# The front of a macaron network kernel: normalisation split into single-tile steps and moved between engines, the side work given places of its own, and the second net's first chunks set among the last of the first net

**Trace summary.** One profiled execution on the slowest core, in us unless ns is written; L12 is line 12 of the kernel. 1 busy time (PEld: TensorE's weight loads), 2 busy tenths in 40 slices (PEclk: granted clock), 3 DMA queues, 4 the chain that ended last, 5 costly groups with the idle time before them and its releaser, 6 DMA issues.

```text
span 1774.2 us, 32744 instructions
## 1 busy us (share of the span) xinstructions
PE 1429.4 (81%) x9906; PEld 1083.5 (61%) x9906; DVE 1026.7 (58%) x2701; ACT 831.9 (47%) x1417; POOL 692.0 (39%) x1275
## 2 busy tenths in 40 slices
PE   5999977527995368999999999999999884329991
PEld 4777765427995145666666666666666553319991
DVE  3676664331223655778777777887777774422224
ACT  3433322103553234667666666666666652105550
POOL 5887678863553122222211122222121001745551
PEclk9999998758998568999999999999999996559996
DMA  6600000006774301111111100111110000136774
GB/s 197 280 1 1 1 13 25 27 29 188 226 230 144 107 30 51 39 46 44 44 44 44 35 24 30 44 44 44 44 44 16 16 1 10 52 103 212 226 224 147
DMA packets 94846, 138.85 MB, mean 78 GB/s; under 512 B 13955, under 2 KB 71819, under 8 KB 92706
## 3 DMA queue, kind: packets, MB, share of 16 engines
q1 hardware_dynamic: 84050, 120.32, 21.5%
q0 software_dynamic: 9088, 16.88, 2.7%
q10 hardware_dynamic: 1616, 0.53, 0.1%
HBM read 88.71 MB, written 50.79 MB: 79 GB/s over the span
## 4 chain that ended last, share of the span: by engine, by line
PE 47%; DVE 6%; ACT 4%; issue 3%; DMA 3%; POOL 3%; SPq 0%; ACTq 0%; POOLq 0%; DVEq 0%
PE banks L1158 11%; PE banks L1173 11%; PE banks L1133 11%; PE banks L663 4%; PE banks L673 4%; POOL sorted L595 3%; ACT work L1268 3%; PE banks L1180 2%; DVE x L861 2%; PE banks L1139 2%; DVE m_rec L1394 1%; PE banks L1198 1%; DMA shared<-mixed 1%; DVE m_own L1394 1%; ACT q_rec L1263 1%
## 5 line engine op out<-in xcount | busy, mean ns | idle before, releaser
L1268 ACT ACTIVATE work<-banks 128x1024 f32<-128x1024 f32 x384 | 377.7, 1024 | 99.6 <-PE banks L1158 98.7
L1394 DVE TENSOR_REDUCE m_rec<-banks 128x2 fp32r<-128x512 f32 x512 | 335.0, 684 | 74.3 <-PE banks L1133 73.2
L1363 POOL TENSOR_SCALAR parts<-shared,headmask 96x256 fp32r<-96x256 f32 x256 | 117.5, 475 | 463.5 <-PE banks L1139 346.0
L706 ACT ACTIVATE work<-banks,work 128x256 f32<-128x256 f32 x312 | 147.7, 473 | 203.2 <-PE banks L663 203.2
L1133 PE MATMUL banks<-wide,q_rec 96*128 96x512 f32 x512 | 227.9, 453 | 5.3 <-DVE m_rec L1394 4.6
L602 POOL DMA_INDIRECT mixed<-shared,row_index x156 | 153.3, 983 | 168.2 <-DVE shared L836 140.6
L1394 DVE TENSOR_REDUCE m_own<-banks 128x2 fp32r<-128x512 f32 x256 | 170.0, 686 | 49.2 <-PE banks L1133 48.7
L673 PEld LDWEIGHTS banks<-work 128*128 128x128 f32 x1248 | 187.6, 192 | 15.8
L663 PE MATMUL banks<-xn,work 128*128 128x256 f32 x624 | 189.2, 388 | 0.0
L673 PE MATMUL banks<-work 128*128 128x128 f32 x1248 | 188.7, 275 | 0.0
L1158 PE MATMUL banks<-q_rec,wide 128*128 128x256 f32 x1024 | 176.7, 295 | 10.4 <-ACT q_rec L1263 6.5
(11 more groups left out here) (252 smaller groups left out, 2403.4 us busy)
## 6 DMA issues: line engine op xcount, KB each, us to landing
work<-in_experts SPq DMA_DIRECT2D x78, 578.0 KB, 4.0
sorted<-shared SPq DMA_DIRECT2D x16, 1032.0 KB, 17.0
xb<-sorted SPq DMA_DIRECT2D x78, 129.0 KB
shared<-mixed SPq DMA_DIRECT2D x16, 512.0 KB, 3.9
shared<-draft_k SPq DMA_DIRECT2D x48, 128.0 KB, 2.6
shared<-draft_q SPq DMA_DIRECT2D x48, 128.0 KB, 2.6
shared<-draft_rq SPq DMA_DIRECT2D x48, 128.0 KB, 2.6
draft_k<-splits SPq DMA_DIRECT2D x16, 256.0 KB, 2.0
```

Source lines behind the costliest of these rows:

```text
L706: nc.scalar.activation(b.h[:, n % 2, m, :], bank[:, m, 0:SLOTS], ACT.Gelu, bias=b.wb[:, n % DEPTH, 1024 + m:1025 + m]).then_inc(s["z_gelu" ...
L1268: nc.scalar.activation(b.p[:, k.slot("unit", P_SLOTS), :].rearrange("p (a n) -> p a n", a=2), bank[:, st:st + 2, :], ACT.Exp, scale=SCALE) ...
L1363: ins = nc.gpsimd.tensor_scalar(b.k_own[0:QK, 4 * g + h, :], b.k_parts[:, g, 0:SEQ], b.headmask[0:QK, h:h + 1], 1.0, ALU.mult, ALU.mult)
L1394: nc.vector.reduce_max(cols[:, t, at:at + 2 * step:step], src.rearrange("p (a n) -> p a n", a=2), AX.X).then_inc(s["s_free"], 1)
```

**Timings so far.**

| what | before |
|---|---|
| median of three runs | 1777.93 us |
| profiled execution, its span | 1776.04 us, 1774.2 us |
| busy: TensorE (PE), VectorE (DVE), ScalarE (ACT), GpSimd (POOL) | 1429.4, 1026.7, 831.9, 692.0 us |
| GpSimd, rows of one tile for routing (L445), 128x256 | 32 times, mean 1221 ns |
| GpSimd, normalising one tile for the net (L399), 128x128 | 64 times, mean 794 ns |
| GpSimd, normalising one tile for the attention (L399), 128x128 | 32 times, mean 798 ns |
| GpSimd, one scatter (L454) | 64 times, mean 978 ns |
| VectorE, reciprocal of the denominators (L504), 128x256 | 16 times, mean 1754 ns |
| TensorE in f32: 256 columns in the attention's sum and product (L297, L303), one 128x128 transpose (L279) | mean 390, 382, 274 ns |
| ScalarE, relu of 128x512 (L335), table load (L706) | 0.60 us, 1.28 us |

**Task.**

```python
def ffn0(x):                         # weights are +1 or -1: 128 -> 512 -> 512 -> 128
    h = s0 * conn_dense(k0, concatenate([x, -x]))
    h = relu(h) * 2
    h = s1 * conn_dense(k1, h)
    h = relu(h) * 2
    return s2 * conn_dense(k2, h)

def attn0(x):                        # linear attention, 32 heads of 4 features
    q, k, v = split(relu(x @ Wqkv.T))
    vk = einsum('bnhe,bnhd->bhed', concatenate([v, ones]), k)
    vk_q = einsum('bhed,bnhd->bnhe', vk, q)
    return (vk_q[..., :4] / (vk_q[..., 4:] + 1e-15)) @ Wproj.T + bias

def moe(x):                          # 8 experts, the best 2 for each token
    topw, sel = top_k(x @ Wr + br, 2)
    return sum over the two of softmax(topw) * (gelu(x @ W1[e] + b1[e]) @ W2[e] + b2[e])

x = x + 0.5 * ffn0(layernorm(x))
x = x + attn0(layernorm(x))
x = x + 0.5 * ffn0(layernorm(x))
x = x + 0.5 * moe(layernorm(x))      # the front prepares and scatters this one's rows
x = x + attn1(layernorm(x))          # softmax attention over own and past states
x = x + 0.5 * moe(layernorm(x))
```

**Patch.** Five things are changed in the front; the stages behind it stay, apart from buffers that move. The passes are laid out anew: chunk 0 of the second net takes pass 7, between chunks 6 and 7 of the first net, which take passes 6 and 8, and its chunk 1 takes pass 9. All side work has places given in fifths of a pass (`LIN_AT`, `ROUTE_AT`, `LAST_ROUTES`, `XN_AT`), and normalising is an event for each tile. Normalising goes from GpSimd to ScalarE as an activation with scale and bias. The statistics use VectorE's `bn_aggr`; GpSimd is left with 8 small steps for three of the norms, and the fourth (the one before the routing) is done by ScalarE's square root and five small steps of VectorE. The attention's product is turned round, so that the denominators come once for each head (32 columns, not 128); the ratio is then transposed and copied (`l_flip`) before the projection. The rows for the scatter have four buffers in place of two.

```diff
...
...
-A_AT = tuple(range(NCH))
-B_AT = tuple(range(NCH, 2 * NCH))
+A_AT = (0, 1, 2, 3, 4, 5, 6, 8)
...
+ACT_EVENTS = ("l_turn", "l_kv", "l_q", "l_flip", "g_turn")
 DVE_EVENTS = ("l_sum", "l_num", "l_proj", "g_lg", "g_rank")
-STATS_OPS = 13
+STATS_OPS = 8
...
+LIN_AT = {"l_xn": (7, 10, 10, 10,), "bias": (11,), "l_turn": (12,), "l_kv": (13, 14,), "l_q": (15,), "l_sum": (16,), "l_num": (17, 18,), "l_flip": (21,), "l_proj": (24,)}
+ROUTE_AT = {"row_sd": (6,), "row_rstd": (7,), "g_rows": (8, 8, 9, 9,), "g_turn": (10,), "g_lg": (11,), "g_pick": (11,), "g_mark": (11,), "g_rank": (13,), "scatter": (13, 13,)}
+LAST_ROUTES = {13: {"row_sd": (6,), "row_rstd": (7,), "g_rows": (8, 8, 9, 9,), "g_turn": (10,), "g_lg": (11,), "g_pick": (11,), "g_mark": (12,), "g_rank": (14,), "scatter": (14, 15,)}, 14: {"row_sd": (8,), "row_rstd": (8,), "g_rows": (8, 9, 10, 10,), "g_turn": (11,), "g_lg": (11,), "g_pick": (12,), "g_mark": (13,), "g_rank": (14,), "scatter": (14, 15,)}, 15: {"row_sd": (6,), "row_rstd": (6,), "g_rows": (8, 9, 9, 12,), "g_turn": (12,), "g_lg": (12,), "g_pick": (13,), "g_mark": (13,), "g_rank": (15,), "scatter": (15, 15,)}}
+XN_AT = (-7, -5, -5, -4)
...
 
...
+    for c, at in enumerate(A_AT):
+        for what, slots in LIN_AT.items():
+            for e, slot in enumerate(slots):
+                put(at, slot, what, c, e)
+        put(at, slot, "bn", c, 2)
+        put(at, slot, "stat", c, 2)
     for c, at in enumerate(B_AT):
-        late = {14: ((1, 2), (1, 3), (1, 4)), 15: ((1, 5), (1, 5), (1, 5)), 13: ((2, 0), (2, 1), (2, 2))}
...
-            beside.setdefault((at + step, slot), []).append((what, c, 0))
+        for what, slots in LAST_ROUTES.get(at, ROUTE_AT).items():
+            for e, slot in enumerate(slots):
+                put(at, slot, what, c, e)
+    for n in range(2, PASSES):
+        if n in A_AT:
+            put(n, XN_STAT_AT, "bn", CHUNK_OF[n], 0)
+            put(n, XN_STAT_AT, "stat", CHUNK_OF[n], 0)
+        for j, slot in enumerate(XN_AT):
+            put(n, slot, "xn", n, j)
...
-        yield "stat", CHUNK_OF[n], layer
-        yield ("l_xn" if layer == 1 else "g_rows"), CHUNK_OF[n], 0
-
-    yield from ready(0)
+        if layer == 1:
+            yield "stat", CHUNK_OF[n], layer
...
-    yield from side(PASSES, 5)
+    for when in sorted(beside):
+        if when >= SPAN * PASSES:
+            yield from beside[when]
...
             for half in range(2):
                 for j in range(2):
                     t = 2 * half + j
-                    mm = pe.matmul(out[:, 256 * half:256 * half + 256], b.kv[:, t, 0:P], b.kv[:, t, P:3 * P],
+                    mm = pe.matmul(out[:, KVW * half:KVW * half + KVW], b.kv[:, t, 0:P], b.kv[:, t, P:P + KVW],
                                    start=j == 0, stop=j == 1)
             mm.then_inc(s["dve_full"], 1)
         elif what == "l_num":
-            pe.wait_ge(s["act_free"], ACT_TURN["l_q", c, 0] + 1)
-            rhs = b.qT[:, SEQ * e:SEQ * e + SEQ]
-            pe.matmul(out[:, SEQ:2 * SEQ], b.kvm[:, e, P:2 * P], rhs, start=True, stop=True)
-            pe.matmul(out[:, 0:SEQ], b.kvm[:, e, 0:P], rhs, start=True, stop=True).then_inc(s["dve_full"], 1)
+            if e == 0:
+                pe.wait_ge(s["act_free"], ACT_TURN["l_q", c, 0] + 1)
+            for j in range(2):
+                t = 2 * e + j
+                mm = pe.matmul(out[:, KVW * j:KVW * j + KVW], b.qT[:, P * t:P * t + P], b.kvm[:, e, :], start=True, stop=True)
+            mm.then_inc(s["dve_full"], 1)
+        elif what == "l_flip":
+            pe.wait_ge(s["dve_free"], DVE_TURN["l_num", c, 1] + 1)
+            for t in range(CT):
+                mm = pe.transpose(out[:, P * t:P * t + P], b.ratio[:, t, :], b.ident[:, :])
+            mm.then_inc(s["act_full"], 1)
         elif what == "l_proj":
+            pe.wait_ge(s["act_free"], ACT_TURN["l_flip", c, 0] + 1)
             for t in range(CT):
-                mm = pe.matmul(out[:, P * t:P * t + P], b.ratio[:, P * t:P * t + P], b.wp0[:, :], start=True, stop=True)
+                mm = pe.matmul(out[:, P * t:P * t + P], b.ratioT[:, P * t:P * t + P], b.wp0[:, :], start=True, stop=True)
             mm.then_inc(s["dve_full"], 1)
...
+    def normalised(out, t):
+        return nc.scalar.activation(out, b.x[:, t, :], ACT.Identity, bias=b.ln[:, 0, t:t + 1], scale=b.ln[:, 4, t:t + 1])
...
+        if what == "xn":
+            if e == 0:
+                stats_are_in(CHUNK_OF[c], 0 if c in A_AT else 2)
+                if c > 0:
+                    act.wait_ge(s["xt_full"], c)
+            ins = normalised(b.xn[:, e, :], CT * CHUNK_OF[c] + e)
+            if e == CT - 1:
+                ins.then_inc(s["xn_ready"], 1)
...
+        elif what == "l_xn":
+            if e == 0:
+                stats_are_in(c, 1)
+                if c > 0:
+                    act.wait_ge(s["act_full"], ACT_TURN["l_turn", c - 1, 0] + 1)
+            ins = normalised(b.l_xn[:, e, :], CT * c + e)
+            if e == CT - 1:
+                ins.then_inc(s["l_xn"], 1)
+        elif what == "row_sd":
+            tiles = slice(CT * c, CT * c + CT)
+            act.wait_ge(s["row_var"], c + 1)
+            nc.scalar.activation(b.ln[:, 2, tiles], b.ln[:, 1, tiles], ACT.Sqrt).then_inc(s["row_sd"], 1)
+        elif what == "g_rows":
+            if e == 0:
+                act.wait_ge(s["row_stat"], ROW_STATS * (c + 1))
+                if c == 0:
+                    act.wait_ge(b.cleared, 16 * CLEARS)
+                if c >= RING:
+                    act.wait_ge(m[f"rows_{c % RING}"], 128 * (c // RING))
+                    act.wait_ge(s["act_full"], ACT_TURN["g_turn", c - RING, 0] + 1)
+            t = CT * c + e
+            ins = nc.scalar.activation(b.rows[c % RING][:, e, :, 0:C], b.x[:, t:t + 1, :].to_broadcast([P, 2, C]),
+                                       ACT.Identity, bias=b.ln[:, 0, t:t + 1], scale=b.ln[:, 4, t:t + 1])
+            if e == CT - 1:
+                ins.then_inc(m["xn_ready"], 1)
...
+        elif what == "l_flip":
+            nc.scalar.copy(b.ratioT[:, :], src).then_inc(s["act_free"], 1)
...
-        mean, diff, var, spare, r, t = (b.ln[:, k, tiles] for k in range(6))
-        even, odd = b.bn[:, tiles, 0:3], b.bn[:, tiles, 3:6]
+        shift, whole, minus, t, r = (b.ln[:, k, tiles] for k in range(5))
+        mean, var = b.mv[:, tiles, 0], b.mv[:, tiles, 1]
         pool.wait_ge(b.bn_done, CT * (BN_TURN[c, layer] + 1))
-        nc.gpsimd.tensor_tensor(mean, even[:, :, 1], odd[:, :, 1], ALU.add).then_inc(done, 1)
-        nc.gpsimd.tensor_tensor(diff, even[:, :, 1], odd[:, :, 1], ALU.subtract).then_inc(done, 1)
-        nc.gpsimd.tensor_tensor(var, even[:, :, 2], odd[:, :, 2], ALU.add).then_inc(done, 1)
+        nc.gpsimd.tensor_scalar(whole, var, LN_EPS, None, ALU.add).then_inc(done, 1)
+        nc.gpsimd.tensor_scalar(minus, mean, -1.0, None, ALU.mult).then_inc(done, 1)
+        pool.wait_ge(done, n + 2)
+        nc.gpsimd.tensor_tensor(r, whole, b.half_power[:, 0:CT], ALU.pow).then_inc(done, 1)
         pool.wait_ge(done, n + 3)
-        nc.gpsimd.tensor_scalar(mean, mean, 0.5, None, ALU.mult).then_inc(done, 1)
-        nc.gpsimd.tensor_tensor(diff, diff, diff, ALU.mult).then_inc(done, 1)
-        nc.gpsimd.tensor_scalar(var, var, 1.0 / C, LN_EPS, ALU.mult, ALU.add).then_inc(done, 1)
+        nc.gpsimd.tensor_tensor(t, r, r, ALU.mult).then_inc(done, 1)
+        pool.wait_ge(done, n + 4)
+        nc.gpsimd.tensor_tensor(t, t, whole, ALU.mult).then_inc(done, 1)
+        pool.wait_ge(done, n + 5)
+        nc.gpsimd.tensor_scalar(t, t, -0.5, 1.5, ALU.mult, ALU.add).then_inc(done, 1)
         pool.wait_ge(done, n + 6)
-        nc.gpsimd.tensor_scalar(diff, diff, 0.25, None, ALU.mult).then_inc(done, 1)
+        nc.gpsimd.tensor_tensor(r, r, t, ALU.mult).then_inc(done, 1)
         pool.wait_ge(done, n + 7)
-        nc.gpsimd.tensor_tensor(var, var, diff, ALU.add).then_inc(done, 1)
-        pool.wait_ge(done, n + 8)
-        nc.gpsimd.tensor_tensor(r, var, b.half_power[:, 0:CT], ALU.pow).then_inc(done, 1)
-        pool.wait_ge(done, n + 9)
-        nc.gpsimd.tensor_tensor(t, r, r, ALU.mult).then_inc(done, 1)
-        pool.wait_ge(done, n + 10)
-        nc.gpsimd.tensor_tensor(t, t, var, ALU.mult).then_inc(done, 1)
-        pool.wait_ge(done, n + 11)
-        nc.gpsimd.tensor_scalar(t, t, -0.5, 1.5, ALU.mult, ALU.add).then_inc(done, 1)
-        pool.wait_ge(done, n + 12)
-        nc.gpsimd.tensor_tensor(r, r, t, ALU.mult).then_inc(done, 1)
-        pool.wait_ge(done, n + 13)
-
-    def normalised(out, t):
-        return nc.gpsimd.tensor_scalar(out, b.x[:, t, :], b.ln[:, 0, t:t + 1], b.ln[:, 4, t:t + 1],
-                                       ALU.subtract, ALU.mult)
+        nc.gpsimd.tensor_tensor(shift, minus, r, ALU.mult).then_inc(done, 1)
...
-        elif what == "xn":
-            if c > 0:
-                pool.wait_ge(s["xt_full"], c)
-            for j in range(CT):
```

(145 more changed lines are left out.)

27 lines of the change are left out of this document (13 added, 14 removed).

**Estimate beforehand.** Only the front changes, bounded by TensorE in attention passes and GpSimd in routing passes; 5 + 29 + 26 + 8 + 2 (start) - 8 = 62 us gained, so 1716 us, range 1700 to 1738.

**Outcome.** New time over old: 0.9553, so faster.

The changed kernel takes 1698.43 us (median of four runs, 1691.53 to 1702.51) against 1776.85 us: a ratio of 0.9553, 95% interval 0.9515 to 0.959. The profiled execution's span is 1698.4 us against 1774.2 us.

A forecast was written before the change was run, and what follows sets the result against it.

The forecast's parts named there:

- GpSimd as the limit of the routing passes: Front, five passes with routing: GpSimd limits them at 21.8 us each; relieved, they take 16 us, giving back 29 us.
- The last pass and the tail: End of the front: last pass 26 us less, its side work waiting for GpSimd; tail to first gelu perhaps 8 us shorter.
- The attention passes: Front, eight passes with attention: TensorE is the limit; filling some idle time gives 0.7 us each, 5 us in all.
- The charge for stalls: Front: stalls from ScalarE's new work, square root table loads and fuller VectorE cost about 8 us.
- The rival: Front: ScalarE, waiting in order, holds up TensorE's relus, 4 to 5 us in 16 passes, 1790 us; slower given chance 0.03.

**Why the direction was right and the time too high.**

**The main cause of the gain.** The front gets 78.45 us shorter, and 57.7 us of that are idle time of TensorE: from the third pass to the first gelu it falls from 97.1 to 39.4 us, because TensorE no longer waits for GpSimd's rows and tiles (31.7 us up to the last pass's result and 15.8 us behind it, now nothing) nor, in the attention passes, for a PSUM bank that VectorE still had to read (10.8 us, now nothing). The other 19.8 us are busy time: less work in the attention's turned product, and the same work at a higher granted clock. Neither the engine nor the places give this alone. Moved to ScalarE at the old places, the normalisation costs 146 us (1922.67 us for 1776.86), since ScalarE waits 6.7 to 6.95 us for the statistics with its work for TensorE behind it. Left on GpSimd at the new places, it gives 1831.25 us. Whether GpSimd would do as well at places chosen for it was not run. With everything at the old places, its faster form alone gave 26 us, and moving one projection gave 8.5 to 12.9 us; if the two added up, which was not run, that would be an estimated 35 to 39 us of the 78.

**GpSimd as the limit of the routing passes: right.** The prediction read 42.71 of 50 us busy on GpSimd against 29.31 on TensorE. With 3.8 us of load for a pass taken off GpSimd in the kernel before, by another form of the same instruction, the last three such passes lost 10 us together and the kernel took 1750.77 us. For the changed kernel it expected passes of 16 us; the two that hold routing alone take 14.54 and 14.26 us, with TensorE busy all the time at full clock. The stretch of five passes fell by 23 us, not 29, because it now also holds the end of an attention that used to lie ahead of it.

**The last pass and the tail: near in size, with a term missing.** Expected were 26 us less for the last pass, since its side work waited for GpSimd, and 29.4 us came (48.03 to 18.64 us). 20.4 us of them are idle time. In the kernel before GpSimd was busy for 38.80 of 48.03 us, with 6.3 us more between scatters, and its rows stood behind eight scatters in its own order. On GpSimd and then on TensorE:

```profile
...
332.38 1.12 POOL L454 DMA_INDIRECT sorted<-shared,slot  x1 [0.17 <-issue]
...
341.39 0.95 POOL L454 DMA_INDIRECT sorted<-shared,slot  x1 [0.30 <-issue]
...
346.64 4.84 POOL L445 TENSOR_SCALAR shared<-x,ln 128x256 f32<-128x256 f32 x4
...
351.77 1.08 PE L312 MATMUL banks<-ident,shared 128*128 128x128 f32 x4 [9.88 <-POOL shared L447]
...
```

The faster form of GpSimd's instruction shortened this pass by only 5.8 us and the longest of these waits from 9.9 to 9.6 us. That the rows no longer stand behind the scatters, and that this gave most of the rest, is read from the traces; no run takes it alone. The remaining 9.0 us are busy time, for which the prediction had no term. The granted clock in the last pass was 0.72 in the mean before, in a pass in which TensorE stood idle for 21.3 us, and 1.00 after, the upper of its two levels all through. The first of each pair of the net's products took, before and after,

```profile
...
L260 PE MATMUL banks<-parts,k 128*128 128x512 f32 x20 | 10.2, 509 | 0.0
...
L276 PE MATMUL banks<-parts,k 128*128 128x512 f32 x20 | 8.1, 404 | 0.0
...
```

with 16 products fewer in the pass as well. Of the 8 us expected in the tail, 5.7 came (46.41 to 40.67 us): the scatters still follow one another at 1.26 us each and end at 323.4 us, 10 us before the first gelu.

**The attention passes: the step that failed.** The prediction gave them 0.7 us each, 5 us in all, because it took TensorE to be the limit at 45.36 of 50 us. The stretch of the eight passes from the third on lost 19.4 us (163.71 to 144.29 us), and a steady pass went from 21.08 to 18.66 us, of which 1.55 us are a wait and 0.87 us work. Three terms were too small.

- The 9% in which TensorE was idle was not unavoidable slack but one wait that came back in each pass: 1.55 us between a projection and the next chunk's sum, which used one bank, until VectorE had added the projection to x. With the projection moved by one place in the kernel before and nothing else, the pass took 19.53 us with TensorE busy for 19.53 us. The Trainium skill's page "Perfetto Trace Analysis", section "Matmuls", advises independent groups of matrix products to rotate through PSUM banks, so that one is emptied while the next is filled. The trace agrees: the wait stood where two groups followed each other in one bank, and vanished with a step of other work between them.
- The turned product saves work of TensorE. A steady pass has 18.66 us of it after and 19.53 us before, 0.87 us less (with the old product put back into the changed kernel it had 19.83 us), where the prediction had 1.2 us saved against 1.1 us for four transposes. It had added up the means of overlapping instructions (0.27 us each). In the trace of the changed kernel the four transposes (L326) start at 143.08 us and the next work at 143.52, so they cost 0.44 us:

```profile
...
143.08 0.60 PE L326 MATMUL banks<-ident,work 128*128 128x128 f32 x4
143.52 1.25 PE L313 MATMUL banks<-work 128*128 128x160 f32 x8
...
```

The page "Perfetto Trace Analysis" of the Trainium skill, section "Tensor Engine Instruction (MATMUL, LD_WEIGHTS)", says that the end of a matrix product in the profile is estimated, not observed. That agrees with these rows: four lengths of 0.27 us lie within one stretch of 0.60 us, and the distances of the starts are what adds up.

- A freer GpSimd counted for more at the start of the stretch. 7.2 us of the 19.4 came in the first two of the eight passes, and GpSimd's faster form alone, with the places as they were, gave 4.4 us there. The attention of a chunk also starts two fifths of a pass later than before, so some of the rest only moved into the next stretch.

**The charge for stalls: too large.** The sum took off 8 us for table loads and for a fuller ScalarE and VectorE, beside passes of 16 us that already held some stalls. From the third pass to the result of the last one TensorE waits 7.4 us for VectorE after the change, 5.0 us of it in the three passes where attention and routing meet, but that is less than the 26.3 us before; for ScalarE it waits 1.7 us. The square root's table is loaded once in the front (1.28 us at 163.57 us), and relus and copies go on under it without another load; the routing's exponential then needs a load of its own at 303.63 us, in the tail, which the kernel before did not have. Behind the first load TensorE waits 0.25 us for a tile, behind the second not at all.

**The range.** 14 us too little for the attention passes and 8 us taken off for stalls, less some 6 us in other terms, is the distance from the predicted 62 us to the measured 78. The range reached down to 1700 us, and the median lies 1.6 us below it; the term that carries it there is the one for the attention passes, 5 us expected for 19.4 us measured.

**The rival.** It had ScalarE stand in order for statistics and rows, at 1790 us. The mechanism is real: with ScalarE at the old places, in the kernel before, it cost 146 us, a larger price than the rival's. It is small here, because the statistics of a chunk start two places or more before ScalarE comes to its tiles. After the first 20 us ScalarE idles for 3.5 us ahead of the net's tiles, 2.0 us ahead of the attention's and 6.3 us ahead of the rows, and TensorE waits for it for 1.7 us up to the last pass's result.

**The new pass order: no part of the gain.** With the old order of the passes put back into the changed kernel the time was 1693.2 us against 1698.43 us, with overlapping intervals, and the first gelu 4.5 us earlier in the trace.

**What to carry to other kernels.**

An engine that is busy for 91% of a stretch may still gain: look for one wait that repeats in each round, above all where two steps after one another write the same PSUM bank, and price its removal at the whole wait. Work that is moved off a loaded engine must go to a place in the other engine's order where its inputs are already in; otherwise the new engine passes the wait on to everything behind it. A step that others wait for should also not stand behind a long run of steps that nobody waits for yet, as the rows stood behind eight scatters. Add up work of TensorE by the distance between starts, not by the mean length of an instruction.

**What was not expected of the hardware.**

On GpSimd the pair of operations matters as much as the size of the tile: for the same 128x128 tile, subtract and multiply took 0.79 us and multiply and add 0.447 us; for 128x256 from a repeated 128x128 input it was 1.22 us and 0.558 us. That alone was worth 26 us in the kernel before (1776.86 to 1750.77 us). ScalarE takes 0.485 us for the same tile and 0.60 us for the rows, so the engine itself was no faster than GpSimd in the better form.

The scatters follow each other on GpSimd at 1.26 us, 0.96 us busy and 0.30 us of issue, alike before the change, after it, and with the normalisation back on GpSimd.
